# Two attentions on one core: the second halves in another order of scores, values and projection

### What does this kernel compute?

```python
h = tokenise(x)                                   # (64 images, 16 tokens, 192)
h = h + attention_0(layernorm(h))                 # 12 heads of 16, strided causal mask
h = h + mixture_of_experts_0(layernorm(h))
h = h + recurrence_and_ffn_1(layernorm(h))
h = h + attention_1(layernorm(h))                 # qkv with a low-rank term by expert, no mask
return h

def attention(x):                                 # both, but for masks and the low-rank term
    q, k, v = split(x @ qkv_w.T + qkv_b)
    a = softmax(q @ k.T * HD ** -0.5 [+ mask])    # 16 by 16 in each image and head
    return (a @ v) @ out_w.T + out_b
```

### Which lines change?

Both attentions' second halves are put in another order; no arithmetic changes. On PE the turned scores `s` come ahead of `values0`, and in attention 1 the second projection of the first half (`pj1`, 0) goes behind `values1`. On DVE five of the eight instructions of `spread(1, 2)` go ahead of `outputs_low(0)` and three between the two pairs of `scores_sum(1)`; the first `softmax_in` comes right behind the first projected pair; the copies of `values(1, 0)` come behind both `softmax_in` and those of `values(1, 1)` behind both `softmax_out`; the second residual pair of the first half goes between the two `softmax_in` (attention 0) or behind `probabilities_low(1)` (attention 1). On ACT the two exponentials stand between the copies of `values0`. The unread products change from 7 to 5 + 4 + 6 in attention 0 (ahead of `pt`, between its pairs, ahead of `ot`) and from 16 + 4 to 5 + 3 in attention 1 (ahead of `ot`, ahead of the last `pj0`), and the banks are given out anew by the same rule.

```diff
+UNREAD = {(0, "pt", 1): 5, (0, "pt", 1, 1): 4, (0, "ot", 1): 6, (1, "ot", 1): 5, (1, "pj0", 1): 3}
...
-ATTENTION_ORDER = (("qkv", 0), ("st", 0), ("values0", 0), ("s", 0), ("values1", 0), ("qkv", 1), ("pt", 0), ("ot", 0),
-                   ("st", 1), ("pj", 0), ("values0", 1), ("s", 1), ("values1", 1), ("pt", 1), ("ot", 1), ("pj", 1))
-ATTENTION_ORDER = (ATTENTION_ORDER, ATTENTION_ORDER[:4] + (("qkv", 1), ("pt", 0), ("values1", 0)) + ATTENTION_ORDER[7:])
+SECOND_HALF = ((("st", 1), ("pj0", 0), ("pj1", 0), ("s", 1), ("values0", 1), ("values1", 1)),
+               (("st", 1), ("pj0", 0), ("s", 1), ("values0", 1), ("values1", 1), ("pj1", 0)))
+FIRST_HALF = ((("qkv", 0), ("st", 0), ("values0", 0), ("s", 0), ("values1", 0), ("qkv", 1), ("pt", 0), ("ot", 0)),
+              (("qkv", 0), ("st", 0), ("values0", 0), ("s", 0), ("qkv", 1), ("pt", 0), ("values1", 0), ("ot", 0)))
+ATTENTION_ORDER = tuple(one + two + (("pt", 1), ("ot", 1), ("pj0", 1), ("pj1", 1))
+                        for one, two in zip(FIRST_HALF, SECOND_HALF))
...
+                    elif (step, hf) == ("values0", 1):
+                        value_bank(hf, 0, 1)
+                        exponential(hf, 0)
+                        value_bank(hf, 0, 3)
+                        exponential(hf, 1)
+                        value_bank_b(hf, 0)
...
                 spread(1, 3)
+                spread(1, 2, range(0, 5))
                 outputs_low(0)
-                spread(1, 2)
-                scores_sum(1)
-                project(0)
-                probabilities(1)
+                scores_sum(1, (0,))
+                spread(1, 2, range(5, HA))
+                scores_sum(1, (1,))
+                project(0, (0,))
+                softmax_in(1, 0)
+                if a == 0:
+                    project(0, (1,))
+                softmax_in(1, 1)
+                values(1, 0)
+                softmax_out(0)
+                softmax_out(1)
+                values(1, 1)
                 probabilities_low(1)
+                if a == 1:
+                    project(0, (1,))
...
                         name = ("pt", a, hf, pr)
+                        if (a, "pt", hf, pr) in UNREAD:
+                            busy(("pt", a, hf, pr), UNREAD[a, "pt", hf, pr])
                         free(name)
...
-                    if (step, hf) == ("pt", 1):
-                        busy((step, a, hf), 7 if a == 0 else 16)
-                    if (a, step, hf) == (1, "pj", 1):
-                        busy((step, a, hf), 4)
+                    if (a, step, hf) in UNREAD:
+                        busy((step, a, hf), UNREAD[a, step, hf])
```

More of the change, by code:

```diff
@@ L791, in attention, with value_bank, value_bank_b @@
                 cb = C_QB0 if a == 0 else C_QB1
-                def values(hf, hl):
-                    for g in (1, 3):
-                        name = ("va", a, hf, hl, g)
-                        filled(name)
-                        nc.scalar.activation(VA[:, hl, 8 * g:8 * g + 8, :],
-                                             bank(name).bitcast(F16).rearrange("p (s n) -> p s n", s=8),
-                                             ACT.Copy).then_inc(v_act_ready, 1)
+                def value_bank(hf, hl, g):
+                    name = ("va", a, hf, hl, g)
+                    filled(name)
+                    nc.scalar.activation(VA[:, hl, 8 * g:8 * g + 8, :],
+                                         bank(name).bitcast(F16).rearrange("p (s n) -> p s n", s=8),
+                                         ACT.Copy).then_inc(v_act_ready, 1)
+                def value_bank_b(hf, hl):
                     name = ("vb", a, hf, hl)
@@ L1234, in two_columns, with scores_sum @@
                     return V.tensor_reduce(dst, src.rearrange("p (l n) -> p n l", l=2), AX, ALU.add)
-                def scores_sum(hf):
-                    for pr in range(2):
+                def scores_sum(hf, pairs_=range(2)):
+                    for pr in pairs_:
                         name = ("st", a, hf, 2 * pr)
@@ L1263, in outputs_low, with project @@
                                         ALU.subtract).then_inc(ot_ready, 1)
-                def project(hf):
-                    for pr in range(2):
+                def project(hf, pairs_=range(2)):
+                    for pr in pairs_:
                         name = ("pj", a, hf, pr)
@@ L1948, in outputs, with project @@
                                     last.then_inc(psum_filled, 1)
-                def project(hf):
+                def project(hf, pairs_):
                     c1 = EARLY["out0"] if a == 0 else LATE["proj"]
-                    for pr in range(2):
+                    for pr in pairs_:
                         name = ("pj", a, hf, pr)
```

28 lines of the change are left out of this document (18 added, 10 removed).

### Where does the old version spend its time?

One profiled execution on the slowest core, in us unless ns is written; L12 is line 12 of the kernel. 1 busy time (PEld: TensorE's weight loads), 2 busy tenths in 40 slices (PEclk: granted clock), 3 DMA queues, 4 the chain that ended last, 5 costly groups with the idle time before them and its releaser, 6 DMA issues.

```text
span 405.8 us, 8821 instructions
## 1 busy us (share of the span) xinstructions
PE 365.1 (90%) x3544; PEld 251.6 (62%) x3544; DVE 347.8 (86%) x786; ACT 227.0 (56%) x376; POOL 118.7 (29%) x155
## 2 busy tenths in 40 slices
PE   3999998699698799999977999987999887988997
PEld 3999947397565566666843444344569435638864
DVE  2979599999879979979999999989998889987972
ACT  3597278754837676876732867571492142436251
POOL 2836205503438092245421148422101010000000
PEclk9999999989689999999999999999999999799996
DMA  7947000310270000000000000000000000000101
GB/s 246 365 148 283 1 0 3 115 65 2 62 323 0 2 2 0 2 2 1 2 0 2 1 1 0 0 2 0 2 2 0 2 0 2 2 2 2 42 3 39
DMA packets 4233, 17.50 MB, mean 43 GB/s; under 512 B 857, under 2 KB 1762, under 8 KB 3682
## 3 DMA queue, kind: packets, MB, share of 16 engines
q1 hardware_dynamic: 4194, 16.95, 11.3%
HBM read 16.16 MB, written 0.79 MB: 42 GB/s over the span
## 4 chain that ended last, share of the span: by engine, by line
DVE 50%; PE 32%; issue 7%; ACT 6%; POOL 2%; DMA 2%; SPq 1%; DVEq 0%; ACTq 0%; POOLq 0%
PE PS L1704 28%; DVE R L1198 4%; DVE R L1528 3%; DVE R L1530 3%; DVE H L1473 3%; DVE Q L1188 2%; DVE Q L1459 2%; DVE R L1084 2%; DMA T<-tok_w 2%; DVE R L1230 1%; POOL rstd L586 1%; ACT Q L987 1%; DVE R L1570 1%; DVE Q L1215 1%; DVE smx L1214 1%
## 5 line engine op out<-in xcount | busy, mean ns | idle before, releaser
L583 POOL TENSOR_SCALAR ve<-mv 128x2 f32<-128x2 f32 (+1 forms) x36 | 10.8, 300 | 105.0 <-DVE mv L1104 81.9
L1704 PE MATMUL PS<-X_hi,R 128*128 128x512 f16 x144 | 39.6, 379 | 1.9 <-DVE gat L1345 1.5
L1704 PE MATMUL PS<-Q,R 64*64 64x32 f16 (+11 forms) x1024 | 30.3, 192 | 6.6 <-DVE Q L1252 3.2
L1704 PE MATMUL PS<-m,Q 128*128 128x192 f16 x384 | 34.2, 246 | 1.2 <-DVE R L1494 0.6
L1704 PEld LDWEIGHTS PS<-Q,R 64*64 64x64 f16 (+1 forms) x1024 | 29.3, 109 | 8.7 <-issue 4.6
L1704 PEld LDWEIGHTS PS<-m,Q 128*128 128x128 f16 x384 | 31.6, 98 | 4.8 <-issue 3.1
L1198 DVE TENSOR_SCALAR R<-Q,K 128x1024 f16<-128x1024 f16 x80 | 32.6, 479 | 0.3
L1704 PE MATMUL PS<-R,K 128*128 128x512 f32 x66 | 31.4, 596 | 1.6 <-issue 1.6
L1704 PE MATMUL PS<-early_a 128*128 128x512 f16 x122 | 30.7, 404 | 0.0
L1704 PE MATMUL PS<-X_hi,late_a 128*128 128x512 f16 (+1 forms) x72 | 26.0, 382 | 4.4 <-DVE X_hi L1178 4.4
L1473 DVE SCALAR_TENSOR_TENSOR H<-PS,gat,H 128x192 f32<-128x192 f32 x64 | 22.9, 411 | 6.6 <-PE PS L1704 6.3
(11 more groups left out here) (251 smaller groups left out, 932.2 us busy)
## 6 DMA issues: line engine op xcount, KB each, us to landing
R<-tok_x SPq DMA_DIRECT2D x8, 480.0 KB, 3.9
T<-tok_w SPq DMA_DIRECT2D x6, 480.0 KB, 7.3
R<-late SPq DMA_DIRECT2D x1, 2632.0 KB, 8.9
T<-moe SPq DMA_DIRECT2D x1, 2304.0 KB, 8.5
T<-moe SPq DMA_DIRECT2D x1, 1728.0 KB, 7.5
R<-full SPq DMA_DIRECT2D x1, 1152.0 KB, 12.4
R<-early SPq DMA_DIRECT2D x1, 776.0 KB, 10.5
out<-H SPq DMA_DIRECT2D x4, 192.0 KB, 1.9
```

The costliest lines, as they stand in the source:

```text
L583: nc.gpsimd.tensor_scalar(ve[:, t:t + w], mv[:, t:t + w, 1], EPS, None, ALU.add).then_inc(pool_step, 1)
L1704: return T_.matmul(o, w, x, start=start, stop=stop, skip_group_check=True)
```

### How fast was the old version?

| | us |
|---|---|
| median of 3 runs | 407.82 (405.48 to 408.25) |
| the profiled execution, its own time | 407.69 |
| span of the profiled execution | 405.8 |
| busy PE, DVE, ACT, POOL | 365.1, 347.8, 227.0, 118.7 |

### Faster or slower?

The kernel now needs 1.5% less time.

The changed kernel takes 401.08 us in the median of 4 executions (400.3 to 403.24), the kernel before 407.17 in 4 of its own beside it: a ratio of 0.985 (0.982 to 0.989), so it is faster by 1.5%. Timed again beside the experiments it took 401.53, against 407.68, ratio 0.984 (0.981 to 0.987). The forecast was 400.0 with a range of 398.6 to 404.8.

The account below looks back on a forecast made before the run. It took DVE to bound the kernel until attention 1's last division, then PE alone; 407.7 - 1.5 (attention 0) - 3.1 (attention 1 to the output products) - 3.1 (last stretch) = 400.0 us, range 398.6 to 404.8.

Parts of the forecast that it names:

- Attention 1 to the output products, -3.1: Attention 1's second half: earlier scaled scores and probabilities on DVE let the output products begin 3.1 us earlier.
- if nothing but the spreads counted, 2.0: Lower bound for attention 1 up to its output products: the moved spreads alone would gain 2.0 us.
- The last stretch, -3.1 at full clock: Attention 1, first output product to last projection: 7.3 us for 10.43 if PE's clock stays up, 3.1 us less.
- Rival B: Attention 1's end: the clock falls again within the last output products, only 0.4 us gained there, 402.7 in all; chance 0.28.
- Attention 0, -1.5: Attention 0's second half: low parts end 1.5 us earlier, and the projection and the experts move by 1.5.
- I leave the clock as it was: Attention 0's projection: of its two pairs, 4.5 us before, one still runs at clock 0.50.
- My bound for that case, 0.6 gained: Attention 0: gain of only 0.6 us if both projected pairs run at half clock, 5.4 for 4.5.
- one sign that I had named for being wrong: Behind attention 0: the prediction is wrong if the experts begin less than 0.6 us earlier.
- my other bound: Attention 0: gain of 2.5 us if neither projected pair runs at half clock.
- C: Both attentions: in-order waits lose a microsecond in each half, 402.0 to 405.1 us, middle 403.6; chance 0.16.
- the half microsecond that I had named as a sign: Sums of scores to output products: wrong if ACT or a bank's release causes a DVE or PE wait over 0.5.
- D: Both attentions: clock falls in the long transposes, unread products delay PE at half speed; slower, 414 to 419 us; chance 0.05.

Follow-up runs that it names:

- experiment 9: The kernel before with only the spreads moved on DVE in both attentions, PE's order unchanged: 409.28 us, ratio 1.003 to the kernel before.
- Experiment 1: The changed kernel without any unread products in attention 1 (its five and three left out): 404.42 us, ratio 0.991 to the kernel before.
- experiment 4: The kernel before with the new order and unread products in attention 0 only, attention 1 as before: 405.61 us, ratio 0.996.
- experiment 6: The changed kernel with three and five unread products added in PE's two gaps between attention 0's norms: 400.17 us, ratio 0.982 to the kernel before.
- experiment 5: The changed kernel itself, unaltered, timed again beside the kernel before: 401.53 us, ratio 0.984.
- experiment 8: The changed kernel with attention 0's unread products as before the change, seven ahead of the turned probabilities: 403.89 us, ratio 0.987 to the kernel before.
- experiment 11: The changed kernel with attention 0 in attention 1's order, five unread products ahead of its output products, others between its norms: 400.31 us, ratio 0.981.
- experiment 10: The changed kernel with the spreads not moved, all eight behind the outputs' low parts again: 405.81 us, ratio 0.993 to the kernel before.

### Why the prediction came out as it did

**The sum.** Forecast -7.7, measured -6.1 and -6.2. Direction and bound were right, and so was the mechanism of attention 1; the term of attention 0 was lost to the clock in the profiled execution, and the term of the last stretch was read from one execution and is smaller than 3.1 in others.

**Attention 1 to the output products, -3.1: right.** -2.84 in every profile with both parts. The chain went step by step as laid out: the first scaled scores 3.9 earlier (4.0), the last division 3.9 earlier (388.77 behind 371.51 for 391.17 behind 370.00), PE waited 0.27 for the bank of the fourth group, which held DVE up nowhere, and ACT was never in the way. The missing 0.26 are the scores (0.1) and the output products, which start 0.69 behind the first of the low parts (390.44 to 391.13), where I had taken 0.55. Only one bound was wrong: "if nothing but the spreads counted, 2.0" is 0.0, by experiment 9. A wait of DVE for PE stood right behind the part that was shortened, and its 0.53 was in my rows.

**The last stretch, -3.1 at full clock: right in size, wrong as a certainty.** -3.04 in the profile, with D at 7.97 in six of nine profiled executions of the new attention 1 with its unread products; in two more PE stopped for 0.45 and 0.76 without a releaser (8.52, 8.81), and once for 1.06, and the clock fell. Rival B is the last of these. Experiment 1 shows what holds it up otherwise. But in the old order the fall was no rule either (11.01, 9.66 in experiment 9, 8.09 in experiment 4), so that the term's mean is less than 3.1: the means of these three and of the nine differ by 1.2, an estimate from few executions. I had written that it "may be a matter of luck there already", and still put the full 3.1 into the sum.

**Attention 0, -1.5: the mechanism right, the sum not.** Up to the output products -0.63 (I had said 0.8), to the first projected product -1.38 (112.51 behind 81.18, 112.48 behind 82.53; I had said 1.5). "I leave the clock as it was" is the step that failed: both pairs went at 0.50 and took 6.3 us from the first product to the last residual sum, for 4.7 before and 3.75 at full clock (experiment 6), and the last residual sum came later than before, +0.21 for A and B together. My bound for that case, 0.6 gained, took a pair at half speed for 2.7; the rows of after show 3.1 to 3.3. So one sign that I had named for being wrong came true in the profile: the experts begin no earlier against the first half, but 0.2 later. In experiments 1, 4 and 5 the fall was shorter and A and B together gained 1.0 to 1.1, in 6, with none, 2.5, my other bound.

**The rivals.** My reading that the clock before fell where the small products of attention 0 came is a little off: it fell at 104.7, 0.2 ahead of the first of them. C: in-order waits ate nothing in attention 1, and 0.65 of PE's time at the fourth group in attention 0 (100.50, behind DVE's copy). That is over the half microsecond that I had named as a sign, but it was off the path: in experiment 8 PE stood idle for 1.25 us ahead of the output products and A was no shorter. D: the run of transposes went at 1.00 (95.9 to 101.6), once more against the Trainium skill's rule ("TensorE: Matmul & The Clock Gate", Part 4), and the fifteen unread products were not in the path (experiment 8).

### What carries over to other kernels?

Two waits in a row on different engines have to be shortened together: the spreads alone gave nothing, the rest of the new order half, both all. What a fall of the clock costs depends on where it lies: beside a DVE-bound stretch it cost 0.2 us in the one execution that shows it (experiment 8), under both projected pairs 2.6 (6.3 for 3.75); so put products that nobody reads, if at all, into the gap ahead of PE-bound work, and only where real work can't stand there. Before a term is read from one execution, look whether that stretch has the same length in others, and when an instruction takes twice its usual time, look at what POOL does beside it.

### What was not expected of the hardware?

- Two kinds of DVE instruction with operands in SBUF alone took longer beside POOL: 1.64 us for 0.56, and 2.58 for 0.67, ending 0.1 to 0.4 behind the end of one of POOL's instructions; moved apart they took 0.56 and 0.67. Not every such instruction did: a maximum over SBUF at 95.34 in experiment 11 kept its 0.55.
- PE stopped in the middle of 128 small products for 0.45, 0.76 and 1.06 us in three of the profiled executions (experiments 10, 11 and 6), with no releaser. An output DMA began about 1.7 us behind the first of these products in every profiled execution with the new attention 1, so it does not set the three apart by itself. Two things in the traces do: in the three, a transfer of 16 KB on the queue that the profile calls `instruction` (q8) began 0.95 to 0.97 us behind the first product, and the output DMA took 2.4 to 2.7 us from issue to landing; in the seven others the last such transfer had begun 0.8 to 2.3 us ahead of the first product, and the DMA took 1.9. Whether that is the cause is open; it wasn't tried.
- Full clock was lost at the end of a stretch in which PE was recorded busy, with small products: in experiment 1 the fall came at 391.2, behind 1.25 us of idle and 2.9 us of these. It stayed at 1.00 through 5.7 us of transposes alone (95.9 to 101.6).
